# Throwaway matmuls on TensorE in the last tile of a recommender kernel

## The diff under test

TensorE gets a helper that multiplies the identity with a piece of the transposed numbers, into the projection's PSUM buffer, where nobody reads it. It waits until VectorE has read what that buffer held. It runs once with 128 columns ahead of each transpose of a split step, and three times with 256 columns after the number part of the last tile's top MLP, before the first matmul that needs the relayout.

```diff
+            def keep_busy(k, count):
+
+                pe.wait_ge(feats_placed, k - 1)
+                nc.tensor.matmul(ps_p[k % 2][:, 0:count, :], ident[:], numT[:, 0, 0:P * count], start=True, stop=True)
+
...
             for k, (t, j, half) in enumerate(STEPS):
+                if half is not None:
+                    keep_busy(k, 1)
                 transpose_pair(k)
...
             for half in range(2):
                 top0_num(TILES - 1, half)
+            for i in range(3):
+                keep_busy(len(STEPS) + 1 - i % 2, 2)
             for chunk in range(len(CHUNKS)):
                 top0(TILES - 1, chunk)
```

## The computation

```python
for w, b in bot:                                  # 256 -> 512 -> 256 -> 128
    x = _leaky(x @ w + b)
emb = jax.vmap(lambda t, i: t[i], in_axes=(0, 1))(tables, cat)      # 26 tables, 64 wide
sp = jnp.einsum('fbe,fep->fbp', emb, proj_w) + proj_b[:, None, :]
feats = jnp.concatenate([x[None], sp], axis=0).transpose(1, 0, 2)   # 1024 x 27 x 128
dots = jnp.einsum('bne,bme->bnm', feats, feats)
out = jnp.concatenate([dots[:, _TRIU[0], _TRIU[1]], num], axis=1)
for w, b in top[:-1]:                             # 607 -> 512 -> 256
    out = _leaky(out @ w + b)
return jax.nn.sigmoid(out @ w_last + b_last).squeeze(1)
```

## Where the time went without the edit

| | |
|---|---|
| median of 3 runs | 169.41 us (168.09 to 171.76) |
| the profiled execution | 169.4 us span, mean granted clock 0.889 |
| TensorE busy | 136.9 us (81%) |
| GpSimd busy | 101.8 us (60%) |
| chain of waits, by engine | GpSimd 43%, TensorE 22%, DMA 16%, issue 15% |

### Its profile

One profiled execution on the slowest core, in us unless ns is written; L12 is line 12 of the kernel. 1 busy time (PEld: TensorE's weight loads), 2 busy tenths in 40 slices (PEclk: granted clock), 3 DMA queues, 4 the chain that ended last, 5 costly groups with the idle time before them and its releaser, 6 DMA issues.

```text
span 169.4 us, 2511 instructions
## 1 busy us (share of the span) xinstructions
PE 136.9 (81%) x858; PEld 115.7 (68%) x858; DVE 61.6 (36%) x169; ACT 45.9 (27%) x161; POOL 101.8 (60%) x112
## 2 busy tenths in 40 slices
PE   0589798576499947876998788998898799998694
PEld 0444354365399937856997777897797688998692
DVE  1463633352146611531375215564225222323021
ACT  3004222221124501340253115444014212223032
POOL 5777777777777777777777777777777700000000
PEclk9999999996569999995599999999999955559789
DMA  5995858424333344232333433323431200000200
GB/s 157 244 248 41 240 89 194 33 27 30 27 26 30 26 57 57 20 27 30 27 27 27 72 35 27 29 23 30 64 43 28 31 9 0 0 4 10 42 0 0
DMA packets 11053, 9.02 MB, mean 53 GB/s; under 512 B 2965, under 2 KB 8514, under 8 KB 11042
## 3 DMA queue, kind: packets, MB, share of 16 engines
q0 software_dynamic: 3328, 3.41, 22.3%
q1 hardware_dynamic: 6914, 4.41, 11.8%
q10 hardware_dynamic: 800, 1.05, 1.8%
HBM read 7.98 MB, written 0.00 MB: 47 GB/s over the span
## 4 chain that ended last, share of the span: by engine, by line
POOL 43%; PE 22%; DMA 16%; issue 15%; DVE 1%; POOLq 1%; ACT 0%; SPq 0%
POOL emb L344 40%; PE ps_g L640 11%; DMA emb<-in_L_rec_tables_dram,index 10%; POOL emb_split L353 3%; PE ps_p L609 3%; DMA inter<-dots 3%; PE ps_h L663 3%; PE ps_h L675 2%; DMA emb_split<-in_L_rec_tables_dram,index_split 2%; PE ps_t L592 2%; DMA cat<-in_r_cat_dram 1%; PE ps_p L604 1%; POOLq L154 1%; PE ps_t L687 1%; SPq L319 0%
## 5 line engine op out<-in xcount | busy, mean ns | idle before, releaser
L344 POOL DMA_INDIRECT emb<-in_L_rec_tables_dram,index x94 | 90.0, 958 | 29.8 <-issue 25.6
L507 DVE TENSOR_TENSOR feats<-ps_p,cols 128x256 f32<-128x256 f32 (+1 forms) x57 | 26.9, 473 | 48.3 <-PE ps_p L604 42.0
L640 PE MATMUL ps_g<-feats 128*128 128x108 f32 x256 | 40.5, 323 | 0.0
L640 PEld LDWEIGHTS ps_g<-feats 128*128 128x128 f32 x256 | 38.7, 237 | 0.7 <-DVE feats L507 0.3
L604 PE MATMUL ps_p<-embT,wp 128*128 128x128 f32 x188 | 31.7, 297 | 0.0
L592 PE MATMUL ps_t<-ident,emb 128*128 128x128 f32 x47 | 15.1, 322 | 18.4 <-DMA emb<-in_L_rec_tables_dram,index 15.6
L604 PEld LDWEIGHTS ps_p<-embT,wp 128*128 128x128 f32 x188 | 27.1, 208 | 1.8 <-issue 1.4
L386 ACT COPY embT<-ps_t 128x128 f32<-128x128 f32 (+1 forms) x57 | 15.0, 263 | 46.2 <-PE ps_t L592 45.8
L520 DVE COPY dots<-ps_g 32x108 f32<-32x108 f32 x64 | 16.6, 259 | 23.5 <-PE ps_g L640 22.5
L395 ACT COPY dots<-ps_g 32x108 f32<-32x108 f32 x64 | 15.5, 242 | 33.8 <-PE ps_g L640 32.9
L592 PEld LDWEIGHTS ps_t<-ident,emb 128*128 128x128 f32 x47 | 7.1, 151 | 25.0 <-DMA emb<-in_L_rec_tables_dram,index 19.8
(11 more groups left out here) (39 smaller groups left out, 64.2 us busy)
## 6 DMA issues: line engine op xcount, KB each, us to landing
emb<-in_L_rec_tables_dram,index POOLq DMA_INDIRECT x94, 3.4
wp<-in_L_rec_proj_w_dram SPq DMA_DIRECT2D x2, 416.0 KB, 5.9
num<-in_r_num_dram ACTq DMA_DIRECT2D x1, 512.0 KB, 3.8
wb<-in_L_rec_bot_w_dram ACTq DMA_DIRECT2D x1, 512.0 KB, 5.1
wb<-in_L_rec_bot_w_dram SPq DMA_DIRECT2D x1, 512.0 KB, 7.6
wt0n<-in_L_rec_top_w_dram SPq DMA_DIRECT2D x1, 512.0 KB
wt<-in_L_rec_top_w_dram SPq DMA_DIRECT2D x1, 512.0 KB
inter<-dots SPq DMA_DIRECT2D x4, 59.5 KB
```

Of the source, the lines that this page charges most:

```text
L344: nc.gpsimd.indirect_dma_start(emb[:, f, :], None, table_rows, bass.IndirectOffsetOnAxis(ap=index[:, t, f:f + 1].bitcast(u32), axis=0),).t ...
L507: nc.vector.tensor_tensor(by_sample(t)[:, :, qs, 2 * j + 1:2 * j + 3], ps_p[k % 2][:, :, 0:QUAD * count].rearrange("p f (g q) -> p g q f", ...
L640: last = nc.tensor.matmul(ps_g[bank % BANKS][:, q, 0:QUAD * FEATS], four.rearrange("p g n -> p (g n)"), four[:, :, 0:FEATS], start=True, s ...
```

## Timing with the edit

New time over old: 1.0389, so slower.

The kernel became slower: 175.90 us, median of 4 runs (175.41 to 176.87), against 169.61 us (168.09 to 171.76), a ratio of 1.0389 with a 95% interval of 1.0313 to 1.0465. The forecast was 161.5 us.

What follows compares the result with a forecast made beforehand. From the last gathers on, TensorE and its clock were taken to bound the kernel: 169.4 - 5.6 - 2.0 + 0.9 - 1.6 = 161.1, set at 161.5 us as some low stretch may stay; range 159.5 to 170.3 us.

Steps and rivals of the forecast that it cites:

- the early matmuls run while the gathers are still awaited: Last tile's split steps: early small matmuls hide under gather waits; only three stand on the path, costing about 0.9 us.
- the clock would not fall in the split steps: Last tile, from about 135 us: throwaway matmuls keep the granted clock full through the split gather's 0.93 us wait.
- The gain at full clock: Last tile: pair products give back 5.6 us, transposes and projections between 136.91 and 145.61 us another 2.0 us.
- The reason given for the 2.0 us: Transposes and projections, 136.91 to 145.61 us: of 5.0 us only 2.0 us return, since their copies do not speed up.
- the second fall, behind the wait for the last relayout, would be prevented: After the 1.91 us relayout wait: three larger matmuls fit into it; 3.3 us at half rate become 1.6.
- The way to the other side: Split steps: 0.7 us gap stays, clock falls at both places, dummies cost 3 x 0.6 us more: 171.2 us; slower 0.13.

## Review

### Why the prediction was wrong

The main cause of the measured outcome, 175.9 us where 161.5 us was forecast and 169.6 us measured before, is a wait that the throwaway matmul brings with it. Each of the ten half-width steps of the last tile (the split steps) transposes, copies out and projects gathered rows. The throwaway matmul ahead of a transpose writes the projection buffer of its own step, which still holds the projection that TensorE issued just ahead; it must wait until VectorE has read it. Before, the transpose needed only ScalarE's copy, and the read of VectorE ran under the next transpose; the projection met that wait one step later, when it had passed. With the change TensorE stands idle for this read five times in the split steps, 2.6 us in all, and after the third of these waits, at about 135.4 us, the clock falls and stays at half for some 20 us. One execution with the change was traced; the other three, at 175.4 to 176.9 us and mean granted clocks of 0.891 to 0.902, are like it.

With the buffer index moved by one (the other buffer), every matmul in its place and no wait left in the split steps, the kernel took 164.2 us in place of 175.9 us. With the wait put in without the small matmuls (the three larger ones in place) it took 173.8 us; without either, it took 162.6 and 162.8 us in two executions and 168.9 and 169.7 us in two others. So even beside the slower two the wait costs some 4.5 us, and the small matmuls that stand in its chain a further 2.1 us.

Where the time lies, by the starts of the same operations in four traces (differences of starts, us):

| stretch | before | the change | the wait alone, with the three larger matmuls | the change with the other buffer |
|---|---|---|---|---|
| first to seventh split transpose | 7.26 | 11.51 | 9.42 | 7.40 |
| from there to the 40 records of pair products | 11.35 | 13.31 | 11.94 | 7.41 |
| these, to the next operation | 7.65 | 6.26 | 7.54 | 4.55 |
| to the first matmul after the relayout | 4.77 | 4.77 | 4.88 | 4.89 |
| that block of the top MLP | 5.61 | 4.17 | 4.25 | 4.27 |
| span | 169.4 | 173.2 | 171.3 | 161.9 |

Against the kernel with the other buffer the change loses 4.1 us in the first row, to the chain of projection, read and transpose and, in its last 3.5 us, to half clock, and 5.9 + 1.7 = 7.6 us in the next two, to half clock. The clock of the kernel before fell as well in the trace, and its mean is nearly the same (0.889, after 0.891): against it the change loses 4.25 us in the first row, to that chain above all, and 2.0 us in the second, where three small matmuls at half clock take 1.4 us, and it gains 1.4 us each in the third and the last, where the clock is back earlier or did not fall.

**That the early matmuls run while the gathers are still awaited** was the step that failed. The prediction counted three small matmuls on the path, 0.9 us, put the other seven at nothing, and did not follow the semaphore that each waits for. They came to wait for VectorE, not under the gather: the six steps from the first to the seventh transpose took 11.51 us in place of 7.26 us, and no split gather was waited for any more. Without the wait the step holds: the same six steps took 7.40 us with all the matmuls in them.

**That the clock would not fall in the split steps** was wrong for the change and right for its matmuls. With the change TensorE was busy for 2.10 of 3, 2.54 of 3 and 1.62 of 2 us from 127 to 135 us, ahead of the fall; with the wait gone it was busy for 3.00 of 3.00 us in each stretch from 127 to 136 us, and the granted clock stayed at 1.00. Small matmuls alone, without that wait, took 165.5 us. Nor is a held clock only their doing: with the three larger matmuls alone two of four executions took 162.6 and 162.8 us, and the one of them that was traced held it; the other two took 168.9 and 169.7 us. What the small ones do, where they bring no wait, is hold it in every execution as far as the times tell: 16 of 16 took 167.1 us or less, against two of 22 before. They cost about 1.5 us for it (164.2 against 162.7 us). Why the clock holds in some executions without them stays open.

**The gain at full clock** was sized well in sum, 5.6 us for the pair products and 2.0 us for the steps between, 7.6 us, less 0.9 us for the small matmuls on the path. From the seventh transpose to the end of the pair products the kernel with the other buffer took 7.41 + 4.55 = 11.96 us, small matmuls included, where before took 19.00 us: 7.0 us less. In part this is luck: the three blocks of eight gave back 0.85 us each where 1.0 was counted, and the block of 40 gave 3.1 us where 2.6 was counted. The reason given for the 2.0 us, that the copies of the transposes do not speed up, is in the traces: they take 0.26 us at a granted clock of 1.00 and of 0.50. The predicted sum of 161.1 us stands close to that kernel's span of 161.9 us. It was started from 169.4 us, which was the span of the execution that gave the rows as well as the median of the first three times, and the time of that execution is 2.4 us more.

**That the second fall, behind the wait for the last relayout, would be prevented** was right: the block of the top MLP behind it took 4.17 us in place of 5.61 us, 1.4 us, where 1.6 us was predicted, and the wait for the relayout did not move (4.77 us in both). With the larger matmuls left out the clock fell there again, and the block took 5.5 us.

**The way to the other side**, a slower kernel of 171.2 us, had the half clock and the three small matmuls at half rate on the path; these cost 0.46 us each, not 0.6 us: the last four split transposes start 3.69 us apart with the change and 3.23 us with the wait alone. What it lacked was the wait: with it, and without the small matmuls, the kernel took 173.8 us, more than any execution of the kernel before (172.2 us at most).

### What to carry to other kernels

A throwaway instruction is not free because its result is unused: its operands bring waits, and such a wait holds up what stands behind it on the engine, as it did the transposes here (five times, 2.6 us). Give it a place to write whose last reader is already waited for at that point, and look in the trace for what ends the idle time ahead of it. Compare span with span and time with time, and before a gain is put down to a change, look how often the unchanged kernel reaches it.

### What the runs showed of the hardware

The clock did not come back with a busy TensorE: with the change it was granted 0.50 from 139 to 154 us while the records show TensorE busy for 15.00 of these 15 us, and it rose only inside the 40 records of pair products, at about 155.9 us. It rose inside the same block before, at about 152.1 us, and in the kernel with the wait alone, at about 155.3 us.

The same program took 162.5 and 163.0 us in two executions and 168.1 to 172.2 us in 20 others, with a higher mean granted clock in the two (0.946 against at most 0.926). The Trainium skill, "TensorE: Matmul & The Clock Gate", in "Part 1: The HAM clock gate", says that the window in which the activity is watched is free-running and is not reset when a kernel starts, and that the same kernel therefore varies from run to run. The spread of times does not contradict that, but no run here shows the monitor itself, and a gather that took 2.74 us in place of 3.49 us is another difference between the two kinds of execution that were traced. The Trainium skill also says there that the clock takes only two values. The windows shown here agree: 0.50 and 1.00, and values between only where the clock changed within the stretch.
